# One fused front for the state-space part, V of attention for all heads at once, and a dispatch whose rows VectorE normalizes

**Trace summary.** How to read it: one execution, slowest core, us unless ns; L and a number is a source line. 1 busy time by engine, 2 the same in 40 slices (tenths; PEclk the granted TensorE clock), 3 DMA queues, 4 the chain that set the end, 5 groups by cost and what they waited for, 6 DMA issues and landing times. The chain is left out here.

```text
span 3495.6 us, 50282 instructions
## 1 busy us (share of the span) xinstructions
PE 2935.5 (84%) x16336; PEld 2314.2 (66%) x16336; DVE 2162.8 (62%) x3738; ACT 1594.0 (46%) x3214; POOL 1406.9 (40%) x1294
## 2 busy tenths in 40 slices
PE   5899998998999539951589999999999638888998
PEld 4676676676776438951478888888887524555787
DVE  5655556556556336645589999999999671222232
ACT  2444434444434124412377777777777322222221
POOL 2645645556455120021056666666666421111000
PEclk8999999999999769985799999999999868888999
DMA  1000000000000133311233233233332300000000
GB/s 74 1 1 1 16 1 2 16 1 1 7 1 1 69 110 120 123 53 52 63 106 119 96 119 120 94 119 117 106 115 95 100 6 6 7 6 0 1 0 24
DMA packets 122608, 180.64 MB, mean 52 GB/s; under 512 B 11108, under 2 KB 95076, under 8 KB 119528
## 3 DMA queue, kind: packets, MB, share of 16 engines
q1 hardware_dynamic: 119272, 168.99, 14.5%
q0 software_dynamic: 3072, 8.39, 0.8%
HBM read 155.33 MB, written 22.02 MB: 51 GB/s over the span
## 5 line engine op out<-in xcount | busy, mean ns | idle before, releaser
L653 POOL TENSOR_TENSOR attn_probs<-attn_probs,attn_rinv 128x1024 f32<-128x1024 f32 (+6 forms) x256 | 355.7, 1396 | 349.4 <-DVE attn_rinv L503 340.1
L581 ACT ACTIVATE attn_probs<-attn_score,attn_nmax 128x1024 f32<-128x1024 f32 (+6 forms) x256 | 213.7, 835 | 238.5 <-DVE attn_nmax L498 236.3
L388 PE MATMUL attn_bank<-attn_pT,attn_V 128*128 128x512 f32 (+3 forms) x832 | 320.2, 537 | 0.9 <-ACT attn_pT L458 0.9
L645 POOL TENSOR_TENSOR attn_rs<-attn_raw,attn_rope 64x512 f32<-64x512 f32 x160 | 238.7, 1492 | 199.1 <-ACT attn_raw L558 192.8
L407 PE MATMUL attn_score<-attn_kT,attn_qT 128*128 128x512 f32 (+3 forms) x1248 | 311.7, 379 | 5.8 <-ACT attn_probs L581 5.8
L1727 ACT ACTIVATE ssm_decay<-ssm_decay,ssm_tab 128x128 f32<-128x128 f32 x1024 | 312.3, 393 | 0.0
L417 PE MATMUL attn_tbank<-main_ident,attn_probs 128*128 128x128 f32 x1376 | 204.9, 282 | 75.2 <-DVE attn_pT L456 59.1
L388 PEld LDWEIGHTS attn_bank<-attn_pT,attn_V 128*128 128x128 f32 x832 | 160.5, 197 | 152.3 <-issue 132.1
L1644 PE MATMUL ssm_ybank<-ssm_wout,ssm_yg 128*128 128x256 f32 x1024 | 245.4, 383 | 3.1 <-issue 3.0
L407 PEld LDWEIGHTS attn_score<-attn_kT,attn_qT 128*128 128x128 f32 x1248 | 219.4, 193 | 42.3 <-issue 5.8
L1599 PE MATMUL ssm_gbank<-mamba_xT,ssm_wg 128*128 128x256 f32 x1536 | 234.6, 301 | 7.6 <-DVE ssm_gate L1801 7.6
(11 more groups left out here) (275 smaller groups left out, 6466.5 us busy)
## 6 DMA issues: line engine op xcount, KB each, us to landing
ssm_decay<-sums_rows SPq DMA_DIRECT2D x128, 512.0 KB, 3.7
ssm_eacb<-decay_rows SPq DMA_DIRECT2D x224, 128.0 KB, 3.0
ffn_w_in<-moe_w_dram SPq DMA_DIRECT2D x16, 1024.0 KB, 6.2
moe_in<-disp_zeros SPq DMA_DIRECT2D x4, 1280.0 KB, 8.5
ffn_rows<-moe_in SPq DMA_DIRECT2D x8, 640.0 KB, 7.1
moe_out<-ffn_result SPq DMA_DIRECT2D x8, 640.0 KB, 6.5
ssm_wx_in<-ssm_wx_dram SPq DMA_DIRECT2D x8, 512.0 KB, 5.4
ssm_wg_in<-ssm_wg_dram SPq DMA_DIRECT2D x8, 512.0 KB, 4.6
```

Of the source, the lines that this page charges most:

```text
L388: last = nc.tensor.matmul(out[:, q0:], V[b][:, j, :], pT[c][:, j, q0:], start=(j == 0), stop=(j == nb - 1))
L581: nc.scalar.activation(probs[u % NP][:, 0:keys_of(i)], score[u % 2][:, 0:keys_of(i)], ACT.Exp, bias=nmax[:, u % NP:u % NP + 1], scale=1.0, ...
L645: nc.gpsimd.tensor_tensor(rs[i][lo:lo + DH // 2, :], raw[i][half, :], rope[half, table, c * BANK:(c + 1) * BANK], ALU.mult).then_inc(sin_d ...
L653: nc.gpsimd.tensor_tensor(row, row, rinv[:, u % NP:u % NP + 1].broadcast_to([P, keys_of(i)]), ALU.mult)\
```

**Old kernel.**

- median of three runs: 3487.86 us
- the profiled execution, its own time / its span: 3497.35 us / 3495.6 us
- busy: PE / DVE / ACT / POOL: 2935.5 / 2162.8 / 1594.0 / 1406.9 us
- mean granted TensorE clock: 0.914 of full speed
- issue of the load of x / first statistics on DVE: 0.75 / 9.58 us
- first projection on PE / first scores: 39.49 / 63.48 us
- first DMA issue of the setup stage / of the tables stage: 1606.41 / 1658.07 us
- first instruction of the state-space loop: 1706.46 us
- softmax rows normalized by POOL in the dispatch: 32, 60.6 us

**Task.**

```python
x = x + attention(layernorm(x))   # 16 query heads, 4 key/value heads of 128, rotary tables on q and k
x = x + experts(layernorm(x))     # 8 experts, top 2
x = x + state_space(layernorm(x)) # 64 heads of 64, state 128
x = x + soft_experts(layernorm(x))# 16 experts of 128 slots, hidden 64
...
v = (x @ Wv.T).reshape(b, s, KVH, DH)
...
mask = iq >= ik - WIN             # keys up to 128 ahead of the query
attn = jax.nn.softmax(scores, axis=-1)
...
proj = input_states @ in_proj_w.T
gate, hBC, dt = jnp.split(proj, [INTER, INTER + CONV_DIM], axis=-1)
x = jax.lax.conv_general_dilated(...)            # four taps per channel
hBC = jax.nn.silu(...)                           # gives hs, Bmat, Cmat
dt = jax.nn.softplus(dt + dt_bias)
...                                              # A_cum: running sums of A * dt; C B^T masked; decays
...
logits = jnp.einsum('bnd,des->bnes', x_n, mu_n)
dispatch = jax.nn.softmax(logits, axis=1)        # over the tokens
slot_in = jnp.einsum('bnd,bnes->besd', x_ln, dispatch)
h = jax.nn.gelu(jnp.einsum('besd,edh->besh', slot_in, W1) + b1[None, :, None, :], approximate=False)
slot_out = jnp.einsum('besh,ehd->besd', h, W2) + b2[None, :, None, :]
```

**Change tried.**

1. The load of x and attention's layer normalization become one stage. x comes in four quarters, statistics of a quarter begin when it is there, four banks instead of two take the transposes, and the weights and tables of attention are loaded in the same stage.
2. V is no longer a product of each round. Before the first round, 16 value tiles (128 tokens by all four heads, 512 columns) are made between the first rotary items, copied, written to DRAM, and read back one head and batch at a time.
3. The state-space setup and tables stages become one stage, with the engines' orders interleaved.
4. In the soft dispatch, VectorE and no longer GpSimd multiplies each row by its reciprocal sum, directly behind the reciprocal; b2 is held on all partitions and added when the bank is emptied, in place of a matmul with one row of ones.

The diff, cut. The new front of attention:

```diff
 
...
+            return part[:, :, 2 * t * P:(2 * t + 2) * P].rearrange("p k (j c) -> p j k c", j=2)
+
+        def banked(t):
+            return bank[t % 4][:, :].rearrange("p (j k c) -> p j k c", j=2, k=DK)
+
+        with nc.Block() as block:
...
+                rows = x_dram.rearrange("(i p) d -> p i d", p=P)
+                for q in range(NQ4):
+                    sp.dma_start(x_sb[:, 4 * q:4 * q + 4, :], rows[:, 4 * q:4 * q + 4, :]).then_inc(x_in[q], 16)
+                    if q == 0:
+                        sp.dma_start(ident[:, :], ident_dram).then_inc(ident_in, 16)
+                for dst, src in constants:
+                    sp.dma_start(dst, src).then_inc(constants_in, 16)
+                sp.wait_ge(constants_in, 16 * len(constants))
+
...
+            def _(dve):
+                v = nc.vector
+
+                def statistics(q):
+                    dve.wait_ge(x_in[q], 16)
+                    for i in range(4 * q, 4 * q + 4):
+                        v.bn_stats(stats[:, i, :], x_sb[:, i, :]).then_inc(stats_done, 1)
+                    for i in range(4 * q, 4 * q + 4):
+                        dve.wait_ge(stats_done, i + 1)
+                        v.bn_aggr(mv[:, i, :], stats[:, i, :]).then_inc(aggr_done, 1)
+                    dve.wait_ge(aggr_done, 4 * q + 4)
+                    v.tensor_scalar(rstd[:, 4 * q:4 * q + 4], mv[:, 4 * q:4 * q + 4, 1], LN_EPS, None, ALU.add).then_inc(var_done, 1)
+
+                def normalize(q):
+                    dve.wait_ge(sqrt_done, q + 1)
+                    v.reciprocal(rstd[:, 4 * q:4 * q + 4], std[:, 4 * q:4 * q + 4]).then_inc(rstd_done, 1)
+                    dve.wait_ge(rstd_done, q + 1)
+                    for i in range(4 * q, 4 * q + 4):
+                        v.tensor_scalar(xn[:, i, :], x_sb[:, i, :], mv[:, i, 0:1], rstd[:, i:i + 1],
+                                        ALU.subtract, ALU.mult).then_inc(rows_ready, 1)
+
+                def rest(t):
+                    dve.wait_ge(copied, t + 1)
+                    v.tensor_tensor(columns(t, xT[1]), banked(t), columns(t, xT[0]), ALU.subtract).then_inc(split, 1)
...
+                for t in range(NT // 2):
+                    pe.wait_ge(rows_ready, 2 * t + 2)
+                    if t >= 4:
+                        pe.wait_ge(split, t - 3)
+                    for j in range(2):
+                        for k in range(DK):
+                            last = nc.tensor.transpose(bank[t % 4][:, (j * DK + k) * P:(j * DK + k + 1) * P],
+                                                       xn[:, 2 * t + j, k * P:(k + 1) * P], ident[:, :])
+                    last.then_inc(transposed, 1)
+
...
+                    copy(2 * q)
+                    copy(2 * q + 1)
+
+
 H, KVH, DH, WIN = 16, 4, 128, 128
 HG = H // KVH
 QT = S // P
 GT = BANK // P
 NG = QT // GT
-
-
-def attention_stage(nc, x_sb, xT, ident, wqkv_d, wo_d, rope_d, mask_d):
+QKCOLS = (HG + 1) * DH
+
+
+def attention_stage(nc, x_sb, xT, ident, loaded, wqk_d, wo_d, values_d):
 
 
```

Attention:

```diff
-    first_items = [(kind, 1, 0, c) for kind in "kqv" for c in range(NG)]
+    first_items = [(kind, 1, 0, c) for kind in "kq" for c in range(NG)]
...
         tbank = [mem.ps(f"tbank{i}", [P, BANK]) for i in range(2)]
         bank = [mem.ps(f"bank{i}", [P, BANK]) for i in range(2)]
...
         with nc.Block() as block:
             @block.sync
...
-                load_wo(0)
+                def load_values(g, b):
+                    sp.dma_start(V[b][:, :, :], values_d[b, bass.ds(g, 1), :, :, :].rearrange("a p j d -> (a p) j d"))\
+                        .then_inc(v_in[b], 16)
+
+                for b in range(B):
+                    for half in range(2):
+                        first, end = half * 4, half * 4 + 4
+                        sp.wait_ge(tile_copied, b * QT + end)
+                        for g in range(KVH):
+                            sp.dma_start(values_d[b, g, :, first:end, :],
+                                         values[:, first:end, g * DH:(g + 1) * DH]).then_inc(values_out[half], 16)
+                    for half in range(2):
+                        sp.wait_ge(values_out[half], (b + 1) * 16 * KVH)
+                    load_values(0, b)
                 with sp.Fori(1, KVH) as g:
                     sp.wait_ge(w_split, g * B)
-                    load_qkv(g)
+                    load_qk(g)
+                    sp.wait_ge(item_done, place(g * B - 1, last_items[0]) + 1)
+                    load_values(g, 0)
+                    sp.wait_ge(item_done, place(g * B, last_items[0]) + 1)
+                    load_values(g, 1)
                     sp.wait_ge(item_done, place(g * B, ("w", -1, 0, NW - 1)) + 1)
                     load_wo(g)
...
                         n0 = (HG if kind == "k" else h) * DH
...
                                  for k in range(DK) for wp, xp in split_products((w, xT))]
                         for n, (wp, xp) in enumerate(pairs):
                             last = nc.tensor.matmul(out[:, :], wp, xp, start=(n == 0), stop=(n == len(pairs) - 1))
-                    elif kind == "v":
-                        for j in range(GT):
-                            t0 = b * S + (c * GT + j) * P
-                            pairs = [(xp[:, k, t0:t0 + P], wp[:, k, (HG + 1) * DH:])
-                                     for k in range(DK) for xp, wp in split_products((xT, w))]
-                            for n, (xp, wp) in enumerate(pairs):
-                                last = nc.tensor.matmul(out[:, j * DH:(j + 1) * DH], xp, wp,
-                                                        start=(n == 0), stop=(n == len(pairs) - 1))
...
+                        wait(pe, v_in[b], (owner - b) * (16 // B) + 16)
                         nb = keys_of(c * GT + GT - 1) // P
                         for j in range(nb):
                             q0 = max(0, j - WIN // P - c * GT) * P
...
                         for x in projected(u) + multiplied(u):
                             item(it, b, x)
 
-                for x in first_items:
+                def value_tile(n):
+                    pe.wait_ge(wv_split, 1)
+                    wait(pe, tile_copied, n - 1)
+                    pairs = [(xp[:, k, n * P:(n + 1) * P], wp[:, k, :]) for k in range(DK) for xp, wp in split_products((xT, wv))]
+                    for m, (xp, wp) in enumerate(pairs):
+                        last = nc.tensor.matmul(score[1][:, n % 2 * BANK:(n % 2 + 1) * BANK], xp, wp,
+                                                start=(m == 0), stop=(m == len(pairs) - 1))
+                    last.then_inc(tile_done, 1)
+
+                for m, x in enumerate(first_items):
                     item(-1, 1, x)
-                pe.wait_ge(consts_in, 32)
+                    for n in range(4 * m, 4 * m + 4):
+                        value_tile(n)
                 scores(0, 0, 0)
+                pe.wait_ge(tile_copied, NT)
                 by_rounds(pe, one_round)
                 for u in range(NU - LAG, NU):
...
+                def copy_value_tile(n):
+                    act.wait_ge(tile_done, n + 1)
+                    if n in (QT, QT + 4):
+                        act.wait_ge(values_out[(n - QT) // 4], 16 * KVH)
+                    nc.scalar.activation(values[:, n % QT, :], score[1][:, n % 2 * BANK:(n % 2 + 1) * BANK], ACT.Copy)\
+                        .then_inc(tile_copied, 1)
 
...
                 round_weights(0, 0)
-                for x in first_items:
-                    project(-1, 1, x)
-                    if x[0] in "kq":
-                        round_turned(-1, 1, x)
+                nc.scalar.activation(wv[0], wv_in[:, :, :], ACT.Copy).then_inc(wv_rounded, 1)
+                for m, x in enumerate(first_items):
+                    copy_raw(-1, x)
+                    for n in range(4 * m, 4 * m + 4):
+                        if n == 4 * m + 3:
+                            round_turned(-1, 1, x)
+                        copy_value_tile(n)
                 exps(0, 0, 0)
                 by_rounds(act, one_round)
```

The state-space front:

```diff
-def mamba_setup_stage(nc, x_sb, x_keep, xT, packed, rows_d, wdt_d, per_head_d):
-
-
-
-
...
                 for g in range(SG):
...
                         p0 = b * SH + g * GH
                         sp.dma_start(eac_d[g, b * QT:(b + 1) * QT].rearrange("i q f l -> (q f) i l"),
                                      e[p0:p0 + GH, :].rearrange("h (i l) -> h i l", l=P)).then_inc(sums_out, 16)
+                ready = ((pk_copied, 2 * (NT // CB)), (pk_copied, 2 * (NT // CB)), (edec_done, 1), (xdec_done, 1))
+                for k, (signal, count) in zip((0, 1, 3, 2), ready):
+                    sp.wait_ge(signal, count)
+                    sp.dma_start(tabs_d[:, :, k * P:(k + 1) * P].rearrange("g p n -> p g n"), tables[k][:, :, :]).then_inc(tabs_out, 16)
                 sp.wait_ge(sums_out, (B + 1) * SG * 16)
-
...
             @block.tensor
             def _(pe):
+                def project_dt():
```

(158 more changed lines are left out.)

312 lines of the change are left out of this document (119 added, 193 removed).

**Effect.** Run time went down by 3.5%.

The changed kernel takes 3370.31 us (median of four runs, 3364.76 to 3375.02), the kernel before 3490.59 us in the same series (3487.6 to 3495.66): a ratio of 0.9653, 95% interval 0.9633 to 0.9673. The profiled execution has a span of 3368.7 us, 126.9 us shorter than the one of before; that execution took 3497.35 us, somewhat more than its median, so the traces show a little more gain than the medians do.

What follows compares the result with a forecast made beforehand. TensorE's order of work was taken to bound attention and dispatch, a serial VectorE chain the state-space front. Attention minus 45, front minus 24, dispatch minus 46: minus 115, rounded to minus 110 for new waits: 3378 us, range 3345 to 3425.

Steps and rivals of the forecast that it cites:

- V out of the rounds: Attention's rounds: removing V's narrow matmuls saves 51 us over seven rounds, counted as 46 because some units will wait for softmax.
- Attention's beginning: Before the first round: wide value tiles add a net 10 us; earlier rows and constants save 9 us.
- State-space front: State-space setup and tables: convolutions and projections fill the softplus chain's waits, row stores end unseen; about 76 us, minus 24.
- Dispatch: Soft dispatch: bias matmuls go and VectorE normalizes the rows, shortening the chain; together minus 46 us.
- the price of the bias matmul: Soft dispatch: the K=1 bias matmuls are 25.0 us of TensorE time and go; adding bias on emptying delays TensorE nowhere.
- rows normalized by VectorE: Soft dispatch: VectorE takes 689 ns against GpSimd's 1893, shortening some twenty of 32 steps by 1.2 us each: minus 23.
- The other side: Attention and dispatch: late V or low-clock wide products give back 50 us, dispatch steps lengthen; 3505 us; chance of slower 0.03.
- V through DRAM arriving late: Attention: V read back late, or wide products at low clock with units softmax-bound, gives back 50 us; no separate chance.
- VectorE's work ahead of the next row maximum: Soft dispatch: normalization on VectorE before the next row maximum lengthens each step; no separate size or chance given.

**Why the prediction was right, and where its terms were off.**

The forecast was 3378 us, in a range of 3345 to 3425; 3370.3 us was measured, and each of the three parts gained. The gain has no single cause. Of the 126.9 us by which the span of the profiled execution fell, the soft dispatch gave 53.6 (TensorE's products no longer stand between bias matmuls with one row of weights, and its waits for normalized rows are shorter), attention 48.4 (V's products left the rounds, in which TensorE is busy 92% of the time, and the first stage got shorter) and the state-space front 23.6.

**V out of the rounds: forecast 46 us saved there; measured 40.4.** The mechanism, a stage in which TensorE is busy 92% of the time, was right: with V alone put back into the rounds, the kernel took 3405.9 us against 3370.3, and the rounds had their old length. V's matmuls were 56.65 us of TensorE's time in the rounds, and TensorE's idle time, nearly all of it waits for the softmax chain and the copies, grew by 18.3 us. The forecast allowed 5 us for such waits on too low a count of V's time (51 us, from one piece of 3.65 us for 24 matmuls; the mean over the rounds was 4.05). Two errors, 13 us of waits and 5.6 us of V's time, partly cancelled. Reading the sum for V's line over the rounds would have shown the 56.65:

```profile
64.57:1142.00 1077.43, 56.65 (x336) 54.87 (x336) 0.96 0.01 4
```

**Attention's beginning: forecast 1 us longer; measured 8.0 us shorter.** This is the mis-sized term of attention. The value tiles were given 24 to 29 us, half of it hidden, less 9 us for V's old work, and a net of plus 10; those terms themselves give only 3 to 5.5. The tiles took 23.18 us. The granted clock was 1.00 from 26.5 to 56.6 us, with TensorE busy 29.85 us of 30.11; before it had been 0.75, with TensorE busy 19.61 us of 25.07, and with V back in the rounds it was 0.79. In that run the first masked scores came at 52.04 us and not at 56.61, so the net cost of the tiles is 4.6 us. The new front gave 12.9 us (first projection at 26.58 us and not at 39.49), not 9: the wait of 5.57 us for the weights went, and most of the rest is normalization, which now begins at 4.97 us, when the first quarter of x is there, and not at 9.58, and ends at 23.35 us and not at 31.24.

**State-space front: forecast 24 us; measured 23.6.** The forecast named convolutions in the waits of the softplus chain and stores that end unseen. Both are real. With two stages again, but the second stage's weights loaded early and the 24 small stores issued in the second stage, the front took 86.2 us and not 100.1: 13.9 of the 23.6 us are what held the stage boundary, the other 9.8 are the single stage with its interleaved orders. (The front repeats within 2.7 us, 73.9 to 76.6, so the second share is the less certain.) Of the 13.9 only 4.4 came while the stores were still issued in the first stage and only their landing was awaited later (95.7 us); the 9.5 us came when the issuing itself moved. So the boundary was held mainly by 24 issues on one queue, which took 11.5 us before, and less by their landing: in the trace of before, 2.3 us lie between the last issue and the next stage.

**Dispatch: forecast 46 us; measured 53.6.** The mis-sized term is the price of the bias matmul, taken as the 25.0 us of its own records. With that matmul alone put back the dispatch grew by 35.2 us. Two things make up the price. First, a matmul with one row of weights between matmuls with 64 rows keeps the weight loads from being overlapped: a pair of bias and product took 1.25 us and a product alone 0.50 (four in 1.99 us), so 32 pairs cost 24 us at the full clock. That this comes near the 25.0 of the records is luck, as a record's time isn't what a matmul adds: with the bias spread over 64 rows, same columns and same count, a pair came every 0.86 us, and the dispatch was 25.6 us shorter than with one row. Second, some pairs ran at the lower of the clock's two levels and took 2.29 us: the 32 pairs, which come in eight blocks of four, took 36.2 us more in all than the products alone, 12 more than the 24. The granted clock of the dispatch was 0.87 with one-row weights, 0.92 with 64 rows and 0.91 without the bias. How the 25.6 us divide between the overlap (12.5 us by the pairs) and the clock follows from these sums; no run held the clock fixed. The Trainium skill, "TensorE: Matmul & The Clock Gate", section "Step-by-step: what each phase is for", says that the time of a weight load goes by columns and not by rows, and that TensorE pulls loads ahead of running matmuls when the row groups don't conflict or when the load goes to the background weight buffer. For the load itself the trace agrees (184 ns for 1 row, 187 ns for 64). The pulling ahead is missing between weights of 1 and of 64 rows, in both directions (0.33 us idle before each load), and is there when both have 64 (the load starts 0.22 us ahead of its matmul); which of the two conditions decides, no run here shows.

The other term, rows normalized by VectorE, was forecast at 23 us, as 1.2 us in some twenty steps; with GpSimd put back alone the dispatch grew by 20.1 us, 18.3 of them TensorE's wait for those rows. The forecast's 28.8 us of such waits before were counted from 2900 us on; over the whole dispatch they were 32.9. The forecast took VectorE's duration from a like operation, 689 ns; it is 754 ns, against GpSimd's 1893. The forecast's sum was also put 2 us below its own terms (25.0 and 23 against 46). The Trainium skill, "VectorE: DVE Perf Modes", section "Mode 2×_2P — use both read ports for one tensor", says that an operation on one 32-bit tensor in SBUF reaches twice the rate of one on two tensors; the trace agrees in kind, 754 ns here against 1.22 us for a two-tensor operation of 128x1024 in the state-space front, less than a factor of two over the whole instruction.

**The other side.** V through DRAM arriving late would have shown as waits of the products with V; those products waited for another engine 0.9 us in all, before and after, each time for a copy of transposed rows and never for V. VectorE's work ahead of the next row maximum was feared to lengthen each step; it added 23.5 us to VectorE's busy time in the dispatch and TensorE's waits in the dispatch got shorter all the same.

**What to carry to other kernels.**

Before an operation is priced by the sum of its own line, look at the line next to it on the same engine: what it does to the neighbour's overlap shows only there, and putting it back alone measures both, with what it does to the clock. A stage boundary waits for the slowest stream, and a queue that issues two dozen small transfers is such a stream even if nobody waits for their landing. Work taken from an engine that is 92% busy came back here at about 70% (40.0 of 58.4 us), and the value products, gathered into a stretch in which TensorE had hardly a gap, ran at the full clock.

**What the runs showed of the hardware that was not expected.**

- One-row weights between 64-row weights: 0.33 us idle before each weight load, 1.25 us a pair at the full clock; with 64 rows in both, no such idle time between them and 0.86 us a pair.
- Among such pairs the granted TensorE clock can fall to the lower of its two levels: before the change, in the last group, the pairs from 3230.44 us on took about 2.29 us each and not 1.25, and from 3228.2 to 3237 us the mean granted clock was 0.59, although TensorE's records covered 7.98 of the 8.8 us. After the change the same place shows 8 records in 1.96 us. With 64 rows in both weights, seven of the eight blocks of four pairs took 3.69 to 3.72 us, with no such pair in them.

One such pair and the half of the next in the timeline of the kernel before, TensorE's matmuls alone:

```profile
3232.73 1.22 PE L2275 MATMUL soft_bank<-soft_w,soft_hidden 64*128 64x256 f32 x2
...
3233.88 1.22 PE L2273 MATMUL soft_bank<-soft_b,soft_ones 1*128 1x256 f32 x2
...
3235.02 1.22 PE L2275 MATMUL soft_bank<-soft_w,soft_hidden 64*128 64x256 f32 x2
```

- Issuing 24 stores on one queue took 11.8 us with the front in two stages (5.50 for 8, 6.33 for 16), about 0.4 to 0.7 us each.
